# Third layer's attention: batches written out, key projections ahead of the output products, first scores among the value projections

### Which function is being tuned?

```python
def _L2_xattn_ref(image_embeds, latents, ...):
    x = layer_norm(image_embeds, ln1_g, ln1_b)
    l = layer_norm(latents, ln2_g, ln2_b)
    q = l @ Wq
    kv = jnp.concatenate([x, l], axis=1) @ Wkv
    k, v = jnp.split(kv, 2, axis=-1)
    q, k, v = (to_heads(q), to_heads(k), to_heads(v))
    w = jnp.einsum('bhqd,bhkd->bhqk', q * scale, k * scale)
    w = jax.nn.softmax(w.astype(jnp.float32), axis=-1)
    out = jnp.einsum('bhqk,bhkd->bhqd', w, v)
    return out.transpose(0, 2, 1, 3).reshape(B, S_lat, INNER) @ Wo
...
x = x + jnp.tanh(g_xattn[2]) * _L2_xattn_ref(ctx_1024, _layernorm(x, axis=-1), ...)
```

### What was edited?

TensorE, ScalarE and VectorE have the four batches written out in place of a loop (GpSimd keeps its loop). The order of the groups begins with four groups of keys, two of queries and the context keys. For every batch but the first, TensorE projects two groups of keys, turns the last inverse of the batch before, projects two more, and then multiplies out the batch before; VectorE adds that product to X ahead of the scaling of the queries. The scores of the first two units are put ahead of the fourth-last and third-last groups of values, with their exponentials on ScalarE among the copies. ScalarE casts the first two pairs' queries behind the four copies that follow the first two groups of queries.

```diff
-        others = [*range(2, HP), *range(2 * HP + 2, GROUPS)]
-        order = [0, 1]
-        for n, g in enumerate(range(HP, 2 * HP + 2)):
-            order += [g, others[n]]
-        order += others[HP + 2:]
...
+        AHEAD_OF_Y = 4
+        FIRST_SCORES = 24
+        order = [*map(k_group, range(4)), q_group(0), q_group(1), 2 * HP, 2 * HP + 1,
+                 v_group(0), k_group(4), q_group(2), v_group(1), k_group(5), q_group(3), v_group(2), k_group(6),
+                 q_group(4), v_group(3), k_group(7), q_group(5), v_group(4), q_group(6), v_group(5), q_group(7),
+                 *map(v_group, range(6, 10))]
...
-        Y_BANK = (7 - GROUPS) % 8
...
+        Y_BANK = 6
+
+        def bank_of(b, n):
+
+            if n < 7:
+                return ((4, 5, 6, 7, 0, 1, 2) if b == 0 else (3, 0, 1, 2, 4, 5, 7))[n]
+            return (3 + n - 7) % 8
...
             @block.tensor
...
-                with pe.Fori(0, B) as b:
-                    hold(pe, in_ready, b + 1)
-                    def bank_copied(n):
+                for b in range(B):
+                    def group_copied(n):
                         if dve_takes(order[n]):
                             hold(pe, dve_copied, b * DVE_OUT + dve_upto[n])
                         else:
                             hold(pe, act_copied, b * ACT_OUT + act_upto[n])
...
+                    def bank_free(n):
+                        before = [m for m in range(n) if bank_of(b, m) == bank_of(b, n)]
+                        if before:
+                            group_copied(before[-1])
+                        elif bank_of(b, n) == Y_BANK and b > 0:
+
+                            hold(pe, batch_done, b)
...
-                    hold(pe, act_copied, b * ACT_OUT + act_upto[GROUPS - 5])
-                    hold(pe, dve_copied, b * DVE_OUT + dve_upto[GROUPS - 5])
-                    scores(0, 0)
-                    scores(0, 1)
-                    hold(pe, act_copied, b * ACT_OUT + ACT_OUT)
-                    hold(pe, dve_copied, b * DVE_OUT + DVE_OUT)
+                    def last_inverse(b):
+                        hold(pe, divided, 1 + 2 * (b * HP + HP - 1) + 1)
+                        turn_inverse(TURNS - 1, 1, 1, b)
+
+                    hold(pe, in_ready, b + 1)
+                    for n in range(AHEAD_OF_Y):
+                        if b > 0 and n == AHEAD_OF_Y // 2:
+                            last_inverse(b - 1)
+                        project_group(n)
+                    if b > 0:
+                        output(b - 1)
+                    for n in range(AHEAD_OF_Y, GROUPS):
+                        if n == FIRST_SCORES:
+                            hold(pe, act_copied, b * ACT_OUT + act_upto[FIRST_SCORES - 3])
+                            hold(pe, dve_copied, b * DVE_OUT + dve_upto[FIRST_SCORES - 3])
+                            scores(0, 0)
+                        elif n == FIRST_SCORES + 1:
+                            group_copied(FIRST_SCORES - 2)
+                            group_copied(FIRST_SCORES - 1)
+                            scores(0, 1)
+                        project_group(n)
 
                     def body(turn, first, last):
                         for u in range(U):
+                            if first and u < 2:
+
+                                hold(pe, act_copied, b * ACT_OUT + ACT_OUT - (2 if u == 0 else 0))
                             ahead(scores, turn, u + 2, last)
...
-                            hold(pe, divided, 1 + 2 * (b * HP + turn * 2 + 1) + 1)
-                            turn_inverse(turn, 1, 1)
 
                     turns(pe, body)
-
-                    hold(pe, divided, 1 + 2 * (b * HP + HP))
-                    for i in range(NT):
-                        for hp in range(HP):
-                            ins = nc.tensor.matmul(ps[:, Y_BANK, i * P:(i + 1) * P], heads_outT[:, hp, i * P:(i + 1) * P],
-                                                   w["l2x_wo"][:, hp, :], start=(hp == 0), stop=(hp == HP - 1))
-                    ins.then_inc(y_ready, 1)
+                last_inverse(B - 1)
+                output(B - 1)
...
             @block.scalar
...
-                with act.Fori(0, B) as b:
-                    def place_queries(slot, hp, part):
+                for b in range(B):
+                    def place_queries(hp, part):
...
-                    exponentials(0, 0)
+                    with_queries = 0
+                    for n, g in enumerate(order):
+                        if not act_takes(g):
+                            continue
+                        project_copies(n, g)
+                        if n > order.index(q_group(1)) and with_queries < 4:
+
+                            if with_queries == 0:
+                                hold(act, dve_copied, b * DVE_OUT + dve_upto[order.index(q_group(1))])
+                            for part in (0, 1):
+                                place_queries(with_queries // 2, with_queries % 2 * 2 + part)
+                            with_queries += 1
+                        if FIRST_SCORES <= n < FIRST_SCORES + 2:
+                            exponentials(0, n - FIRST_SCORES)
...
             @block.vector
...
-                with dve.Fori(0, B) as b:
+
+                def add_output(b):
...
+                for b in range(B):
                     for n, g in enumerate(order):
+                        if n == AHEAD_OF_Y and b > 0:
+                            add_output(b - 1)
                         if not dve_takes(g):
                             continue
```

More of the change, by code:

```diff
@@ L1704, in dve_takes, with q_group, k_group, v_group @@
             return g < 2 * HP + 2
-        others = [*range(2, HP), *range(2 * HP + 2, GROUPS)]
-        order = [0, 1]
-        for n, g in enumerate(range(HP, 2 * HP + 2)):
-            order += [g, others[n]]
-        order += others[HP + 2:]
-        place = {g: n for n, g in enumerate(order)}
+        def q_group(hp):
+            return hp
+        def k_group(hp):
+            return HP + hp
+        def v_group(n):
+            return 2 * HP + 2 + n
+        AHEAD_OF_Y = 4
+        FIRST_SCORES = 24
@@ L1714, in stage_l2_attention @@
+        order = [*map(k_group, range(4)), q_group(0), q_group(1), 2 * HP, 2 * HP + 1,
+                 v_group(0), k_group(4), q_group(2), v_group(1), k_group(5), q_group(3), v_group(2), k_group(6),
+                 q_group(4), v_group(3), k_group(7), q_group(5), v_group(4), q_group(6), v_group(5), q_group(7),
+                 *map(v_group, range(6, 10))]
+        assert sorted(order) == list(range(GROUPS))
         act_upto = [sum(act_takes(h) for h in order[:n + 1]) for n in range(GROUPS)]
@@ L1715, in stage_l2_attention, with bank @@
         dve_upto = [sum(dve_takes(h) for h in order[:n + 1]) for n in range(GROUPS)]
-        def bank(g):
-            return ps[:, (place[g] - GROUPS) % 8, :]
-        Y_BANK = (7 - GROUPS) % 8
-        def values_out(g):
+        Y_BANK = 6
[3 more added lines that the diff above has]
+            return (3 + n - 7) % 8
+        def bank(b, g):
+            return ps[:, bank_of(b, order.index(g)), :]
@@ L1724, in values_out, with keys_out @@
+        def values_out(b, g):
             c, half = divmod(g - 2 * HP - 2, 2)
             rows = P if c < NT else CTX
-            return values[0:rows, c, half * 512:(half + 1) * 512], bank(g)[0:rows, :]
-        def keys_out(g, j, rows):
+            return values[0:rows, c, half * 512:(half + 1) * 512], bank(b, g)[0:rows, :]
+        def keys_out(b, g, j, rows):
             a, z = HALVES[j]
             if g < 2 * HP:
-                return k_stack[rows[0]:rows[1], 2 * (g - HP) + j, 0:SEQ], bank(g)[a:z, :]
+                return k_stack[rows[0]:rows[1], 2 * (g - HP) + j, 0:SEQ], bank(b, g)[a:z, :]
@@ L1733, in keys_out @@
             first = (g - 2 * HP) * 8
             return (k_stack[rows[0]:rows[1], first:first + 8, SEQ:KEYS].rearrange("p (h j) s -> p h j s", j=2)[:, :, j, :],
-                    bank(g)[a:z, 0:4 * CTX].rearrange("p (h s) -> p h s", s=CTX))
+                    bank(b, g)[a:z, 0:4 * CTX].rearrange("p (h s) -> p h s", s=CTX))
         def turns(eng, body):
@@ L1818, in _ @@
                 pe.wait_ge(cleared, 1)
-                pe.sem_inc(batch_done, 1)
                 pe.sem_inc(expd, 2)
@@ L1832, in bank_copied, with project_group @@
                             hold(pe, act_copied, b * ACT_OUT + act_upto[n])
[L1834 to L1841, removed]
+                    def bank_free(n):
[4 more added lines that the diff above has]
+                            hold(pe, batch_done, b)
+                        elif b == 0 and n == 4:
                             pe.wait_ge(*norm.ready(B - 1))
-                        out = bank(g)
+                    def project_group(n):
+                        g = order[n]
+                        bank_free(n)
+                        out = bank(b, g)
                         if g < 2 * HP:
@@ L1858, in _, with output @@
```

(40 more changed lines are left out.)

### Where does the old version spend its time?

How to read it: one execution, slowest core, us unless ns; L and a number is a source line. 1 busy time by engine, 2 the same in 40 slices (tenths; PEclk the granted TensorE clock), 3 DMA queues, 4 the chain that set the end, 5 groups by cost and what they waited for, 6 DMA issues and landing times. The chain is left out here.

```text
span 2028.3 us, 44273 instructions
## 1 busy us (share of the span) xinstructions
PE 1771.4 (87%) x13308; PEld 1314.7 (65%) x13308; DVE 1276.9 (63%) x2903; ACT 1045.0 (52%) x2165; POOL 692.3 (34%) x648
## 2 busy tenths in 40 slices
PE   5679989788999997998999899899969889999664
PEld 3557656678888894886687588678746533333554
DVE  5543377428888986664666566566589776765532
ACT  4133357146656665554755555565438436666222
POOL 2000011027777763352353255235221132110065
PEclk9879989789999998999999999999979979999777
DMA  2300000000000000000000000000030000000022
GB/s 74 142 1 0 0 1 0 1 1 1 1 1 1 1 1 1 2 1 3 1 1 1 2 2 0 3 2 1 2 113 0 1 0 1 1 1 1 1 62 61
DMA packets 18804, 25.04 MB, mean 12 GB/s; under 512 B 2043, under 2 KB 15807, under 8 KB 17855
## 3 DMA queue, kind: packets, MB, share of 16 engines
q1 hardware_dynamic: 17599, 20.66, 3.0%
q0 software_dynamic: 1024, 2.10, 0.4%
HBM read 17.64 MB, written 5.11 MB: 11 GB/s over the span
## 5 line engine op out<-in xcount | busy, mean ns | idle before, releaser
L2061 DVE TENSOR_REDUCE l2x_neg_max<-ps 128x1 f32<-128x589 f32 x256 | 195.5, 765 | 168.4 <-PE ps L1869 166.6
L1437 POOL TENSOR_TENSOR l1f_sums<-l1f_sim 128x2048 f32<-128x2048 f32 x64 | 238.3, 3735 | 104.6 <-DVE l1f_chosen L1586 88.9
L1470 PE MATMUL ps<-l1f_diagonal,l1f_chosen 128*128 128x128 f32 x2048 | 239.5, 277 | 24.6 <-DVE l1f_chosen L1586 15.3
L1470 PEld LDWEIGHTS ps<-l1f_diagonal,l1f_chosen 128*128 128x128 f32 x2048 | 234.5, 193 | 35.5 <-DVE l1f_chosen L1586 18.1
L2010 ACT COPY l2x_probsT<-ps 128x256 f32<-128x256 f32 x256 | 95.5, 373 | 215.9 <-PE ps L1897 214.9
L1897 PE MATMUL ps<-ident,product_keys 128*128 128x128 f32 (+1 forms) x1280 | 200.6, 280 | 5.9 <-DVE l2x_probsT L2067 3.6
L2002 ACT ACTIVATE product_keys<-ps,l2x_neg_max 128x589 f32<-128x589 f32 x256 | 194.0, 758 | 7.3 <-DVE l2x_neg_max L2061 4.1
L1790 POOL TENSOR_TENSOR l2x_q_low<-early_experts,l2x_q_high 64x512 fp32r<-64x512 f32 x128 | 163.3, 1276 | 88.3 <-ACT l2x_q_high L1976 63.1
L2660 DVE TENSOR_REDUCE l3f_neg_max<-ps 128x2 f32<-128x1024 f32 x128 | 153.6, 1222 | 62.6 <-PE ps L2543 59.3
L1586 DVE SCALAR_TENSOR_TENSOR l1f_chosen<-l1f_sums,l1f_top,ps 128x1024 f32<-128x1024 f32 x128 | 157.5, 1271 | 33.5 <-ACT ps L1534 32.7
L1914 PE MATMUL ps<-l2x_probsT,product_keys 128*64 128x128 f32 (+1 forms) x2560 | 168.3, 277 | 6.1 <-ACT l2x_probsT L2010 3.2
(11 more groups left out here) (439 smaller groups left out, 3401.5 us busy)
## 6 DMA issues: line engine op xcount, KB each, us to landing
early_experts<-in_l0f_w SPq DMA_DIRECT2D x2, 1024.0 KB
early_experts<-in_l3f_w SPq DMA_DIRECT2D x1, 2048.0 KB, 7.7
product_keys<-in_l3f_w SPq DMA_DIRECT2D x1, 2048.0 KB, 12.7
sorted_rows<-zeros SPq DMA_DIRECT2D x1, 1472.0 KB, 16.6
l3m_rows<-sorted_rows SPq DMA_DIRECT2D x4, 320.0 KB, 4.9
product_keys<-in_l1f_wq SPq DMA_DIRECT2D x1, 1024.0 KB, 7.0
product_keys<-in_l1f_wqT SPq DMA_DIRECT2D x1, 1024.0 KB, 9.0
sorted_y<-l3m_y SPq DMA_DIRECT2D x2, 512.0 KB, 3.2
```

The lines of the kernel that those rows point to most:

```text
L1437: nc.gpsimd.tensor_tensor(sums[:, n % SUM_SLOTS].rearrange("p h (i j) -> p h i j", i=K), sim[:, t % 2, h:h + 2, :].unsqueeze(3).broadcast_ ...
L1470: ins = nc.tensor.matmul(TURNED[:, c * P:(c + 1) * P], chosen[:, n % CHOSEN_SLOTS, h % 2, c * P:(c + 1) * P], diagonal[:, t % 2, h, :], st ...
L2061: nc.vector.tensor_reduce(neg_max[:, u % 2:u % 2 + 1], S(u), AX.X, ALU.max, negate=True).then_inc(maxed, 1)
```

### How fast was the old version?

| | before |
|---|---|
| time, median of 3 runs | 2029.92 us (2028.4 to 2032.71) |
| the profiled execution's own time | 2030.97 us |
| its span | 2028.3 us |
| TensorE (PE) busy | 1771.4 us, 87% |
| VectorE (DVE) busy | 1276.9 us, 63% |
| ScalarE (ACT) busy | 1045.0 us, 52% |
| GpSimd (POOL) busy | 692.3 us, 34% |

### What was expected?

TensorE was taken to bound the stage, busy 130.00 of 135 us, so only its waiting could go. Savings of 11.1 + 5 + 2 - 2, about 16 us, gave 2014 us, with a range from 2006 to 2022.

### Faster or slower?

New time over old: 0.9907, so faster.

The changed kernel took 2011.6 us (median of 4 runs, 2008.16 to 2015.4), the kernel before beside it 2030.7 us. The ratio is 0.9907 with a 95% interval of 0.9882 to 0.9932, about 19 us less. Its four times lie in two pairs, 2008.16 and 2008.81 us, and 2014.39 and 2015.4 us. The span of the profiled execution fell from 2028.3 to 2012.5 us; that execution itself took 2014.39 us and is of the longer pair.

What follows compares the result with a forecast made beforehand.

Steps and rivals of the forecast that it cites:

- The empty instructions: First and last turn of every batch: constant batches drop the empty instruction behind each wait, 2 us saved on all four.
- The loop's jump back: TensorE before the projections: the 5.3 us of issue where the loop jumps back goes entirely.
- Keys ahead of the output products: Where batches meet: three quarters of TensorE's 5.0 us inverse and 2.7 us output-product waits go, 3.8 + 2.0 us.
- The first scores among the values: First scores' 6.3 us wait for ScalarE's exponentials over four batches: with four value groups behind them, some 5 us goes.
- ScalarE falling behind: Four groups with copies and query casts: ScalarE some 4 us behind, within the banks except 0.5 us a batch, 2 us lost.
- Fresh code as the way to a slower kernel: Written-out batches: TensorE stalling 1.8 us at three places per batch loses 22 us, giving 2036 us; slower had chance 0.06.

### Why was the prediction right in its total and wrong in its parts?

About 16 us less was forecast, 2014 us, and the kernel took 2011.6 us, some 19 us less. The total came close by luck: the empty instructions gave some 12 us more than was put on them, the early scores took some 10 us where 5 us were to be gained, and the two misses nearly cancel. The main cause of the gain is that the waits of the written-out batches lost the empty instruction behind them. With that instruction put back on TensorE, ScalarE and VectorE, and all else as changed, the kernel took 2026.49 us, a ratio of 0.9978 to the kernel before in place of 0.9907: 14.4 of the 19 us. In the traces of the stage the difference is 13.7 us.

- **The empty instructions: the term that was mis-sized.** The prediction put 2 us on them in all four batches. They cost 14.4 us: 9.5 us in the units of scores, transposes and sums, the rest in the projections and at the end of the stage. The prediction took TensorE's 5 us without work in 135 us of a batch as the time that could go, and a tenth of it as the gain. That reading failed twice. Of the 5 us, about 2 us were waits where two batches meet, which were counted elsewhere already; the units proper of that batch had 3.05 us, and 2.07 us in the changed kernel. And idle time was no bound: the same units became 2.55 us shorter, of which 1.6 us came out of time that the profile counts as busy, with the same matmuls. Comparing turns shows the cost. Four pairs of units in a last turn went from 16.44 to 15.88 us and back to 16.44 us with the empty instruction, while the middle turns, which keep it, stayed at 4.12 to 4.13 us a pair.
- **The loop's jump back: right.** The 5.3 us of issue ahead of the projections are gone, also in the kernel that has its batches written out and nothing else.
- **Keys ahead of the output products: right in mechanism, smaller than forecast.** The waits for the last inverse and before the output products fell from 5.0 to 0.8 us and from 2.7 to 0.6 us. But writing out alone had taken them to 3.0 and 2.3 us, as VectorE answers sooner without the empty instruction: put back on all three engines, it raises the one such wait for an inverse that the changed kernel keeps from 0.8 to 1.2 us. The kernel with written-out batches, keys ahead and the new order, but no early scores, took a ratio of 0.9856, against 0.9891 for written-out batches alone: 7 us by the ratios, though the traces show only 3.5 us of it in this stage, where 5.8 us were forecast.
- **The first scores among the values: the step that failed.** The prediction said that "some 5 us should go" of the wait for the first exponentials. In its place TensorE, in the profiled execution, waits 7.8 us ahead of the scores and then runs some 3 us of each batch at half clock. With the scores put back behind the values the kernel took 2003.3 us, and the changed kernel beside it was at 0.9908 against its 0.9856: the early scores cost some 10 us. Much of the price hangs on the clock: the shorter executions of the changed kernel, at 2008.13 and 2008.49 us, lie only 5 us above.
- **ScalarE falling behind: seen, and not followed far enough.** The prediction let ScalarE fall some 4 us behind over four groups and allowed 2 us for it, for the banks. Its own bounds, 2.43 us for ScalarE against 0.88 us for TensorE, give up to 6.2 us; the trace shows 3.7 us at the fourth, a group of keys that TensorE had projected by about 961.6 us and that ScalarE began to copy at 965.30 us. The projections do wait 2.0 us for VectorE's key parts, but the delay goes on. The casts of the queries hold back ScalarE's copy of the next keys, VectorE stands 3.40 us for it and is then behind with everything after it, up to the copy of the last queries but one. The first scores take that copy's bank, and wait for it at 2 us a batch. ScalarE's copy of those keys and VectorE's rows in the changed kernel's second batch:

```profile
965.30 1.17 ACT L2018 CAST l2x_k_stack<-ps 64x512 fp32r<-64x512 f32 x2
...
966.50 1.39 DVE L2101 TENSOR_TENSOR l2x_k_stack<-ps,l2x_k_stack 64x512 fp32r<-64x512 f32 x2 [3.40 <-ACT l2x_k_stack L2018]
...
975.17 1.89 DVE L2106 TENSOR_SCALAR early_experts<-ps 128x512 f32<-128x512 f32 x3
977.45 0.77 DVE L2111 TENSOR_REDUCE l2x_neg_max<-ps 128x1 f32<-128x589 f32 x1 [0.39 <-PE ps L1895]
```

  The second of the three copies that begin at 975.17 ends at about 976.4 by its share of 1.89 us; the scores start at 976.56. With the scores put back behind the values VectorE stands the same 3.40 us, and TensorE has no such wait.
- **Fresh code as the way to a slower kernel: fell.** No stall of TensorE was found at a new batch. The page that shows the stand ahead of the scores as issue misleads: with an empty instruction behind the wait the same stand is put down to VectorE's query copy, and moving the scores by two groups cut it from 1.96 to 0.83 us.

The Trainium skill, "Runtime: NRT & Kernel Launch", section "Instruction fetch mechanics", says that code in sequence is fetched ahead, and that a taken branch to a page that is not held must wait for it. The traces agree: the jump's wait of up to 1.8 us is gone, and written-out batches show none in its place. That the wait was a fetch, no row shows.

What stays open is why the changed kernel's times fall into two groups, 6 to 8 us apart. The clock is the likely reason: the mean granted clock is 0.937 or 0.938 in its four shorter executions and 0.932 to 0.934 in its six longer ones. With the empty instruction put back on TensorE alone, the clock fell in only one batch of four, and where it did not fall the stretch from the last sums of one batch to the first transposes of the next was 1.4 us shorter than in the profiled execution of the changed kernel, whose clock fell in all four. It is not shown, as both traces of the changed kernel are of the longer kind.

### What carries over to other kernels?

An instruction that only stands behind a wait costs time on the engine that sets the pace, and as much again on the engines that answer it; compare the turns of a loop that have it with those that don't, as part of the cost lies in time that the profile counts as busy, and idle time is no bound for it. Work that is put early to hide a wait must not take a buffer that the slowest of the side engines frees last: ask which copy frees it, and follow that engine's queue from the first delay on. A change of several parts is to be split: here one part gave as much as the whole or more, and another took some 10 us of it back.

### What did the runs show that was not expected?

- One empty instruction is cheap and many are not: by the page's counts the kernel with them back has 42,836 instructions against 41,506, and 1,330 more took 14.4 us, about 11 ns each on average over three engines.
- Behind a stand of 1.96 us TensorE's granted clock was 0.62 over the next 3.6 us, and it fell in all four batches; after stands of 0.83 us and 1.1 us at nearly the same place it stayed at 1.00. But the length does not decide it: with the empty instruction put back on TensorE alone the stand was 2.15 us in all four batches, and in three of them the clock stayed at 1.00. Where it falls, the early scores pay twice, once for the wait and once, with at least 1.4 us, for the clock.
- Written-out batches moved fewer instruction bytes, not more. Of the queues that carry instructions (packets, MB, share; here the changed kernel's), the first had 98 packets and 1.61 MB before, the second 83 and 0.68 MB:

```profile
q8 instruction: 89, 1.46, 0.3%
q14 instruction: 59, 0.48, 0.1%
```
